# Pixel-major list values, four one-hots a step and a later table copy in a metaformer kernel

## What was changed

List values and the step marks are laid out by pixel, with the six 128-blocks of the list innermost. A search step makes four one-hot blocks in place of three, so that the list is read after step 5 and not after step 6; TensorE takes the blocks at other slots, two at a time. A group of heads is taken behind the comparison of steps 3, 6 and 8 rather than ahead of that of steps 3 and 6 and after step 8. The table copy waits until the row maxima of the round are turned, which is at the end of the max part. The DRAM tensor `parts` has the part ahead of the channel, and the channels by place in the head and then by head, so that a load reads 8 x 768 values in one piece per partition, and the store is three transfers.

```diff
-        RH = RHf.rearrange("p h (j b) -> p j b h", b=6)
+        RH = RHf.rearrange("p h (j b) -> p h j b", b=6)
...
-        bone = moments[:, :, :].rearrange("p a h -> p (a h)").bitcast(BF16).rearrange("p (b h) -> p b h", b=6)
+        bone = moments[:, :, :].rearrange("p a h -> p (a h)").bitcast(BF16).rearrange("p (h b) -> p h b", b=6)
...
-        LIST_AT = {17: (0, 3), 22: (3, 6), 27: (6, 9), 32: (9, NA)}
+        LIST_AT = {14: (0, 2), 16: (2, 4), 19: (4, 6), 21: (6, 8), 24: (8, 10), 26: (10, NA)}
...
                 if kl is not None:
+                    if ka is not None:
+                        sp.wait_ge(S["max_parts"], at(ka, 4, 4))
                     copy_rows(kl, ka)
...
-                        pool.dma_start(scr["parts"][n, :, :, :], parts).then_inc(S[f"parts_out{n}"], 16)
+                        for part in range(3):
+                            pool.dma_start(scr["parts"][n, part, :, :, :].rearrange("d h n -> h d n"), parts[:, part, :]
+                                           ).then_inc(S[f"parts_out{n}"], 16)
...
-                            pool.dma_start(dst[g * HD:(g + 1) * HD, :, :],
-                                           scr["parts"][n, :, part, :].rearrange("(h d) n -> d h n", d=HD)
+                            pool.dma_start(dst[g * HD:(g + 1) * HD, :, :], scr["parts"][n, part, :, :, :]
                                            ).then_inc(S["heads_in"], 16)
...
-                    step(v.tensor_tensor(bone[:, :, :], steps[:, 0:6, :], steps[:, 1:7, :], ALU.subtract))
+                    step(v.tensor_tensor(bone, steps[:, 0:6, :].rearrange("p m h -> p h m"),
+                                         steps[:, 1:7, :].rearrange("p m h -> p h m"), ALU.subtract))
...
-                    step(v.tensor_scalar(RH[:, 0, :, :], bone[:, :, :], K[0:H, C_W:C_W + 1], None, ALU.mult))
-                    step(v.tensor_tensor(RH[:, 1, :, :], bone[:, :, :], bc(K[0:H, C_HROW:C_HROW + H], [H, 6, H], 1), ALU.mult))
+                    step(v.tensor_scalar(RH[:, :, 0, :], bone, K[0:H, C_W:C_W + 1], None, ALU.mult))
+                    step(v.tensor_tensor(RH[:, :, 1, :], bone, bc(K[0:H, C_HROW:C_HROW + H], [H, H, 6], 2), ALU.mult))
                     for j in range(3):
-                        step(v.tensor_tensor(RH[:, 2 + j, :, :], bone[:, :, :], bc(sp3[:, j, :], [H, 6, H], 1), ALU.mult))
+                        step(v.tensor_tensor(RH[:, :, 2 + j, :], bone, bc(sp3[:, j, :], [H, H, 6], 2), ALU.mult))
...
                 for i in range(SEARCH):
-                    if ka is not None and i in (3, 6):
-                        heads_out(i // 3 - 1)
                     if kd is not None:
                         compare(i)
...
-                        if 2 <= i < 6:
-                            one_hots(3 * (i - 2), min(3 * (i - 2) + 3, NA))
-                        if i == 6:
+                        if 2 <= i < 5:
+                            one_hots(4 * (i - 2), min(4 * (i - 2) + 4, NA))
+                        if i == 5:
                             read_list()
+                    if ka is not None and i in (3, 6, 8):
+                        heads_out((3, 6, 8).index(i))
                     if kd is not None:
                         narrow(i)
                 if ka is not None:
-                    heads_out(2)
                     heads_out(3)
```

More of the change, by code:

```diff
@@ L457, in one @@
                         hold(pool, outer["pool_held"])
-                        pool.dma_start(scr["parts"][n, :, :, :], parts).then_inc(S[f"parts_out{n}"], 16)
+                        for part in range(3):
+                            pool.dma_start(scr["parts"][n, part, :, :, :].rearrange("d h n -> h d n"), parts[:, part, :]
+                                           ).then_inc(S[f"parts_out{n}"], 16)
                     for n, (dst, order) in enumerate(((QS, (0, 0, 1, 1, 0, 2)), (KS, (0, 1, 0, 1, 2, 0)))):
-                        pool.wait_ge(S[f"parts_out{n}"], at(kl, 16, 16))
+                        pool.wait_ge(S[f"parts_out{n}"], at(kl, 48, 48))
                         hold(pool, outer["pool_held"])
                         for g, part in enumerate(order):
-                            pool.dma_start(dst[g * HD:(g + 1) * HD, :, :],
-                                           scr["parts"][n, :, part, :].rearrange("(h d) n -> d h n", d=HD)
+                            pool.dma_start(dst[g * HD:(g + 1) * HD, :, :], scr["parts"][n, part, :, :, :]
                                            ).then_inc(S["heads_in"], 16)
@@ L1850 @@
     scr = {
-        "parts": nc.dram_tensor("parts", (2, C, 3, KTOK), BF16, kind="Internal").ap(),
+        "parts": nc.dram_tensor("parts", (2, 3, HD, NH, KTOK), BF16, kind="Internal").ap(),
         "current": nc.dram_tensor("current", (2 * NPIX, C), F32, kind="Internal").ap(),
```

## The program it belongs to

```python
x1 = _ln_c(x)                                   # layer norm over channels
y = conv_general_dilated(x1, conv_w, ...)       # 7x7 taps, dilation 5, one output map
imp = sigmoid(gelu(batch_norm(y)))
xs = x1 * imp
_, idx = top_k(imp[:, 0].reshape(B, -1), 768)   # 768 pixels of 12100 in each image
idx = sort(idx, axis=1)
tokens = take_along_axis(xs_by_pixel, idx) + make_pos(12100, 128)[idx]
# 8 heads of 16: attention over the 768 tokens, projection, layer norm, MLP, layer norm
xf = xf.at[arange(B)[:, None], idx].set(t2)
x = x + xf
```

## Where the time went without the edit

| | |
|---|---|
| time, median of 3 runs (lowest to highest) | 10738.5 us (10711.21 to 10738.91) |
| profiled execution: its time, its span | 10732.27 us, 10730.7 us |
| TensorE matmul, weight load: busy | 7231.7 us (67%), 4650.1 us (43%) |
| VectorE, ScalarE, GpSimd: busy | 6358.3 us (59%), 4960.1 us (46%), 2143.7 us (20%) |
| one round, as the first row maximum of two rounds shows | 3999.6 to 4255.6 us |
| table copy: size, median from issue to landing | 6050 KB, 22.3 us |
| loads of queries, of keys: size, median to landing | 192 KB, 6.4 us and 13.1 us |

### Profiler output for the unedited kernel

One profiled execution on the slowest core, in us unless ns is written; L12 is line 12 of the kernel. 1 busy time (PEld: TensorE's weight loads), 2 busy tenths in 40 slices (PEclk: granted clock), 3 DMA queues, 4 the chain that ended last, 5 costly groups with the idle time before them and its releaser, 6 DMA issues. The chain is left out here.

```text
span 10730.7 us, 151677 instructions
## 1 busy us (share of the span) xinstructions
PE 7231.7 (67%) x44262; PEld 4650.1 (43%) x44262; DVE 6358.3 (59%) x14744; ACT 4960.1 (46%) x9025; POOL 2143.7 (20%) x2069
## 2 busy tenths in 40 slices
PE   4677777666666676666667666666677545767666
PEld 4344444344444443333344444443342334666665
DVE  5666666666666666666666666666666586233332
ACT  5454444444444444444444444444452785133333
POOL 1211112111112111121111111122111121222221
PEclk7777777777777777777777777777776776676775
DMA  5343344444444333344443333334332455478888
GB/s 156 104 110 103 104 111 106 106 108 107 107 113 111 103 101 101 101 108 107 107 104 101 101 101 101 101 103 103 102 101 68 161 190 172 157 307 310 311 312 307
DMA packets 1243729, 1472.34 MB, mean 137 GB/s; under 512 B 483227, under 2 KB 1044638, under 8 KB 1238710
## 3 DMA queue, kind: packets, MB, share of 16 engines
q1 hardware_dynamic: 874518, 938.57, 28.8%
q0 software_dynamic: 77360, 205.50, 8.9%
q10 hardware_dynamic: 291056, 318.54, 8.7%
HBM read 872.39 MB, written 793.38 MB: 155 GB/s over the span
## 5 line engine op out<-in xcount | busy, mean ns | idle before, releaser
L551 ACT ACTIVATE pmem<-pair 128x768 f32<-128x768 f32 x1536 | 1208.1, 809 | 1756.3 <-PE pair L1094 1178.2
L870 DVE TENSOR_REDUCE mx<-pair 128x1 f32<-128x768 f32 x1536 | 1420.7, 953 | 497.2 <-PE pair L1064 380.7
L503 ACT ACTIVATE XT<-XT,Bn,A 110x128 f32<-110x128 f32 x3520 | 1496.6, 488 | 122.6 <-issue 83.4
L1064 PE MATMUL pair<-kmem,qmem 96*128 96x384 bf16 x3072 | 1073.8, 447 | 591.3 <-DVE mx L870 385.4
L957 PE MATMUL bank<-K,XR 128*110 128x128 f32 x3520 | 1046.1, 297 | 385.9 <-DMA XR<-in_x 360.1
L1094 PE MATMUL pair<-qmem,kmem 99*128 99x384 bf16 x3072 | 948.4, 421 | 499.7 <-ACT pmem L551 328.3
L958 PE MATMUL bank<-WGc,XR 128*110 128x113 f32 x7040 | 1218.2, 277 | 0.0
L647 DVE BATCH_NORM_STATS2 ST<-XT 110x6 f32<-110x128 f32 x3520 | 744.1, 279 | 682.5 <-ACT XT L486 641.7
L958 PEld LDWEIGHTS bank<-WGc,XR 128*110 128x110 f32 x7040 | 1127.4, 195 | 11.4 <-issue 11.4
L486 ACT ACTIVATE XT<-bank 110x512 f32<-110x512 f32 (+1 forms) x896 | 528.7, 590 | 1026.4 <-PE bank L958 1011.9
L1672 ACT ACTIVATE OT<-bank 128x440 f32<-128x440 f32 x704 | 507.7, 768 | 1002.9 <-PE bank L1784 757.7
(11 more groups left out here) (278 smaller groups left out, 11574.0 us busy)
## 6 DMA issues: line engine op xcount, KB each, us to landing
table<-current SPq DMA_DIRECT2D x32, 6050.0 KB, 22.3
FT<-table SPq DMA_DIRECT2D x352, 550.0 KB
out<-OT ACTq DMA_DIRECT2D x352, 550.0 KB
XR<-in_x SPq DMA_DIRECT2D x864, 220.0 KB, 3.5
current<-XT ACTq DMA_DIRECT2D x96, 1210.0 KB
GR<-glog SPq DMA_DIRECT2D x384, 256.0 KB, 6.7
glog<-PG SPq DMA_DIRECT2D x160, 605.0 KB
current<-XT SPq DMA_DIRECT2D x64, 1210.0 KB
```

Of the source, the lines that this page charges most:

```text
L503: ins = a_.activation(XT[:, h, :], XT[:, h, :], ACT.Identity, bias=Bn[:, h:h + 1], scale=A1[:, h:h + 1])
L551: a_.activation(PR[n % 4][:, :, :], halves(PS[n % 2]), ACT.Exp).then_inc(S["exp_done"], 1)
L870: v.tensor_reduce(mx[:, n:n + 1], halves(PS[n % 2]), AX.XY, ALU.max).then_inc(S["max_read"], 1)
L1064: ins = t.matmul(PS[n % 2][:, a, 0:HALF], QS[0:KROWS, h, q * 128:(q + 1) * 128], KS[0:KROWS, h, a * HALF:(a + 1) * HALF], start=True, stop ...
```

## Measured

Run time went down by 7.0%.

The kernel takes 9983.74 us (median of 8 runs, 9966.48 to 9992.7), against 10735.81 us before in 8 runs (10711.21 to 10743.93): 752 us less. The ratio is 0.9302 with a 95% interval of 0.9292 to 0.9312. The profiled execution spans 9999.9 us, where that of before spanned 10730.7.

The account below looks back on a forecast made before the run. TensorE was taken to carry the round, standing still in the exp part for VectorE's search counts. From 10738 us, less 450 (14 us times 32 images), less 90, plus 60, gave 10258, predicted as 10260 us, range 10060 to 10510.

Parts of the forecast that it names:

- the places in the search: Exp part: heads behind the comparison and earlier list slots take perhaps half of 6 us of TensorE waits an image.
- the list products: Exp part: five products between a step's counts and narrowing fall from 15.1 to 4.1 us, removing about 11 us of wait.
- the gaps at a round's start: Before the score products: 187.3 us in 28 gaps, read as waiting for queries and keys; half goes, 90 us.
- the copy: Moved beside the gate stores, it makes them end later, near the dense part's start: 60 us back as new wait.
- half of the other 6 us: Exp part: share of TensorE's remaining count waits an image, beyond the long wait's 11 us, that heads and list slots take.
- larger rows of queries and keys: Round's start: with the copy moved, larger rows help remove half of TensorE's 187.3 us of gaps, 90 us together.
- 42 us of gate stores: Exp part: gate-store transfers lie at 0.5 to 0.7 for 42 us, then rest until the list's gathers, leaving the copy room.
- The strongest way to the other side: Copy pushes gate stores past the exp part, ScalarE delays the dense part 5 us beyond savings: 10900 us; slower 0.08.

Follow-up runs that it names:

- places alone: Kernel before with four one-hot blocks a search step, earlier list slots and heads behind the comparison, nothing else: 10362.47 us, ratio 0.9665.
- the list's places: Kernel before with four one-hot blocks a step, list read after step 5, earlier list slots, heads unmoved: 10529.12 us, ratio 0.9816.

## Review

### Why the prediction missed

The prediction gave 10260 us, at best 10060, a gain of 480; the kernel takes 9983.74 us, a gain of 752. The main cause of the measured outcome is that TensorE no longer stands in the exp part for VectorE's search counts: with the list's layout and the places in the search alone, and without the two changes of transfers, the kernel took 9939.6 us against 10730.89, and the exp part fell from 104.1 to 82.0 us a round. 18.2 of these 22.1 us are TensorE's idle time, most of it the waits for counts, which fell from 19.3 to 3.5 us a round; 3.9 us are products that took less time, at a mean granted clock of 0.71 for 0.68.

The step that failed is the price of the places in the search. In the prediction's own terms: it gave the list products some 350 us, and alone they gave 390; it gave the places some 100 us, and they gave 365 alone and 401 on top of the layout (791 less 390); it gave the gaps at a round's start 90 us, and they gave nothing; it took 60 us back for the copy, and copy and storing by part took 44.

**The list products: right.** The prediction priced them at 4.1 us for 15.1, plus 0.4 us for the steps read across. They take 3.6 us, and the steps 1.41 us for 0.51, so 0.9 more. It gave this 11 us an image. With the layout alone the exp part was 12.4 us shorter and the kernel 390 us faster, which is 12.6 us for each of 31 rounds. The Trainium skill's page "SBUF — State Buffer" (section "Door 1: The DMA port swizzle") says that consecutive accesses within a 16-byte line run at full bandwidth and that each step to a new line costs. The trace agrees in direction for VectorE's writes: 660 values of 2 bytes took 3.51 us (5.3 ns each) with a step of 60 bytes between writes, and 0.84 us (1.3 ns each) in runs of six.

**The places in the search: the term that was mis-sized.** The prediction took "half of the other 6 us" of waits, 3 us an image or about 96 us. These places alone gave 365 us. It priced the waits by their own length and took half of them. The short waits did go: the waits for counts fell from 19.3 to 13.5 us a round, by 5.8 us, about twice what it took, yet a round became 12.0 us shorter: 7.9 in the exp part, 2.9 in the dense and 1.3 in the max part. The rest are things that the prediction put at nothing. VectorE's wait for a free one-hot buffer, which had held up its counts, fell from 15.6 to 8.7 us a round. Waits of TensorE on other lines fell too: in the exp part for one-hot blocks (1 us a round), for ScalarE and without a releaser (together some 1.5), and in the max part for row maxima (2.1). The dense part's products took 2.8 us less, at a granted clock of 0.877 for 0.848. Why the row maxima and the dense part's clock followed stays open. That the list's places pay 202 us of the 365 is measured; the other 163, by difference, go with the heads taken behind the comparison.

A wait can also cost more than its length by the clock behind it. This shows in the kernel before around its long wait, which belongs to the list products and not to the places; the windows give busy times of the engines, then the granted clock, DMA share and GB/s:

```profile
4066.00:4070.00 4.00, 3.92 (x28) 0.92 (x28) 4.00 (x3) 4.00 (x8) 0.00 (x0) 1.00 0.69 153
4070.00:4082.00 12.00, 0.00 (x0) 0.00 (x1) 11.59 (x10) 1.45 (x3) 0.00 (x0) 0.68 0.53 139
4082.00:4089.00 7.00, 7.00 (x45) 2.65 (x45) 1.69 (x3) 3.81 (x7) 0.00 (x0) 0.58 0.00 0
4089.00:4094.00 5.00, 2.62 (x28) 1.34 (x26) 2.84 (x9) 1.64 (x4) 0.00 (x0) 1.00 0.02 3
```

TensorE ran at a granted clock of 1.00 (2.4 GHz), stood for 12 us, and then worked 7 us without a pause at 0.58, mostly at 1.2 GHz, before it had 1.00 again. A pair of score products took 0.80 us behind the wait and 0.48 us at the full clock, and ScalarE's exponentials wait for it. With the layout alone this wait went, and TensorE was busy 2.5 us less in an exp part, at 0.716 for 0.680, of the 12.4 us that the part became shorter. With the places alone it was busy as long as before (66.9 us for 66.7), at a lower clock (0.645 for 0.680): in the exp part the clock gave none of their gain.

**The gaps at a round's start: wrong.** The prediction read 187.3 us in 28 gaps as waiting for queries and keys, and took 90 us off. They are 184.8 us after, and 184 to 190 us in each of the kernels with parts of the change, whatever was done to the copy or to the transfers of queries and keys. 27 of them are about 7 us long, and the program's hardware loop holds 28 of the 35 rounds (4 to 31), so it jumps back 27 times. TensorE's branch at the line of the loop (PEldq is its sequencer; count, then duration in ns as minimum, median and maximum, first and last start) lies in the gap: the first begins at 875.2 us, and the next score product at 883.0.

```profile
L287 PEldq COMPARE_BRANCH  x28: 83/3648/4410, 875.2 to 7868.6; - x28
```

It takes 3.6 us, about half of the gap, and 83 ns once, at the loop's end, where it doesn't jump. So the gaps belong to the loop's turn and not to data. The Trainium skill's page "Runtime: NRT & Kernel Launch" (section "Instruction fetch mechanics") says that a taken branch whose target lies outside the instructions at hand makes an engine fetch them by DMA before it goes on. The trace agrees so far that five packets of the instruction queues start in the gap from 4243.8 to 4251.0 us; that TensorE waits for them is not shown, and no run here takes the loop away.

**Queries and keys by part: no gain, and the visible wait was not the last one.** The prediction gave the larger rows of queries and keys a share in those 90 us. Alone they left the time as it was (ratio 0.9996, 0.9986 to 1.0005). In the dense part a wait of 11.8 us a round for image rows vanished, but a chain on VectorE ended only 2.6 us after it, and TensorE stands for its mask instead: 334.8 us with this change alone, where the rows had cost 327.4.

**The copy: the sign was right in the whole, by luck.** The prediction took 60 us back, because the later gate stores would hold up the dense part. Alone the held copy gained 78 us, and 95.2 us of VectorE's gaps at the start of the max part went with it. On top of the layout and the places, copy and storing by part together cost 44 us. No wait for gate stores is seen: the max part is 2.7 us shorter, and the exp part 4.0 us longer because fewer of its rounds ran at the higher granted clock (4 of 25 at 0.69 or more, against 16; on average 0.653 against 0.712). Why stays open. The prediction also read 42 us of gate stores out of its DMA row, which shows nine slices of 3.6 us, 32 us; no term of the sum hangs on it.

The strongest way to the other side, that the gate stores would end behind the exp part, didn't come: they end within it. In one round the last is issued at 3974.9 us and the transfers have fallen under two tenths by 3994, while the exp part ends at 4021.3.

### What to carry to other kernels

An estimate that adds up the waits of one line can come out low: here 5.8 us of waits went and a round became 12.0 us shorter, because waits on other lines fell with them and later products ran at a higher clock. So look also at what the engine that is waited for stands for itself. A long wait can cost more than its length where the clock falls with it: of the 12.4 us that the long one gave back, 2.5 were products that took less time. Before a transfer is made better because an engine waits for it, look at what the other engines do in that wait: a chain that ends just behind it takes its place. Put the loop over the dimension that lies side by side in memory into the innermost place of a VectorE write, even where an operand must be broadcast for it.

### What was unexpected in the hardware

TensorE, ScalarE and VectorE stand together for one to three stretches of 4 to 10 us near the end of the exp part, in nearly all rounds of every kernel of the study. Before, in TensorE's timeline:

```profile
4141.64 0.82 PE L1094 MATMUL pair<-qmem,kmem 99*128 99x384 bf16 x2 [6.18 <-issue]
...
4153.65 1.52 PE L1094 MATMUL pair<-qmem,kmem 99*128 99x384 bf16 x4 [6.90 <-ACT pmem L551]
```

For the first the trace has no releaser, and the second is a wait for ScalarE, which itself stands 7.97 us without one that the trace shows. The first began at 4135.5 us, 9 us behind GpSimd's first indirect gather of the round at 4126.55 us. After the whole change the gathers begin at 3980.90 us and the stretches come with them. Counted from the start of the exp part, the first gather moved from 73 to 48 us and the first stretch from 82 to 58 us:

```profile
3996.92 0.82 PE L1097 MATMUL pair<-qmem,kmem 99*128 99x384 bf16 x2 [6.37 <-ACT pmem L554]
...
4007.49 0.82 PE L1097 MATMUL pair<-qmem,kmem 99*128 99x384 bf16 x2 [5.72 <-ACT pmem L554]
```

What holds the engines then was not tried. Loads of instructions don't show in it: before, from 4134 to 4154 us, the only queue with packets is that of the gathers (449 packets, 0.72 MB). VectorE's gaps of about 4 us at the start of the max part (25 between 300 and 7600 us) were of the same kind, without a shown releaser, and those went when the table copy, the transfer beside them, was moved.
